# Gated attention and routed experts, two layers: an early table one step sooner, statistics, maxima and ramps reordered

**Profile.** How to read it: one execution, slowest core, us unless ns; L and a number is a source line. 1 busy time by engine, 2 the same in 40 slices (tenths; PEclk the granted TensorE clock), 3 DMA queues, 4 the chain that set the end, 5 groups by cost and what they waited for, 6 DMA issues and landing times.

```text
span 306.3 us, 8447 instructions
## 1 busy us (share of the span) xinstructions
PE 269.1 (88%) x2204; PEld 232.7 (76%) x2204; DVE 215.2 (70%) x1074; ACT 188.6 (62%) x602; POOL 182.1 (59%) x209
## 2 busy tenths in 40 slices
PE   7798799778869999999988899776999999999990
PEld 6566566556869989999987466453599999999990
DVE  3899698964487788888776486888768465655550
ACT  2768788532648778888823888683175656666640
POOL 6156888782637745555562348888756747555553
PEclk9999999965979999999999999999699999999997
DMA  7997100167538989988208201111887899888600
GB/s 202 341 408 291 42 30 31 39 221 221 150 101 249 285 244 275 275 220 253 96 22 229 69 1 41 48 52 57 275 276 193 239 275 281 258 247 285 199 23 0
DMA packets 39965, 53.97 MB, mean 176 GB/s; under 512 B 5707, under 2 KB 26321, under 8 KB 39664
## 3 DMA queue, kind: packets, MB, share of 16 engines
q1 hardware_dynamic: 35088, 43.94, 48.4%
q0 software_dynamic: 4544, 9.09, 8.2%
q10 hardware_dynamic: 288, 0.40, 0.5%
HBM read 43.00 MB, written 11.36 MB: 177 GB/s over the span
## 4 chain that ended last, share of the span: by engine, by line
PE 51%; DVE 16%; POOL 9%; issue 8%; ACT 5%; DMA 5%; SPq 3%; POOLq 1%; DVEq 0%; ACTq 0%
PE bank L1246 19%; PE pO L1257 19%; POOL sorted_rows L382 5%; DVE ROW L800 3%; PE bank L1234 3%; POOL ROW L371 3%; DMA rows<-sorted_rows 2%; PE pO L1119 2%; DVE bnB L690 2%; DMA sorted_rows<-ROW,slot 2%; PE bank L1063 2%; PE bank L1173 2%; ACT xn L484 2%; PE pO L1179 1%; DVE V L652 1%
## 5 line engine op out<-in xcount | busy, mean ns | idle before, releaser
L562 ACT ACTIVATE hT<-bank,stage 128x128 f32<-128x128 f32 x312 | 87.9, 364 | 33.2 <-PE bank L1246 33.2
L1246 PE MATMUL bank<-rT,stage 128*128 128x128 f32 x624 | 85.7, 282 | 0.3 <-DVE rT L951 0.3
L382 POOL DMA_INDIRECT sorted_rows<-ROW,slot x64 | 63.6, 993 | 33.2 <-issue 17.4
L1257 PE MATMUL pO<-W,hT 128*128 x624 | 82.8, 278 | 0.0
L1246 PEld LDWEIGHTS bank<-rT,stage 128*128 128x128 f32 x624 | 78.2, 197 | 1.1 <-DVE rT L951 0.5
L1257 PEld LDWEIGHTS pO<-W,hT 128*128 128x128 f32 x624 | 76.6, 194 | 0.0
L417 POOL DMA_INDIRECT out_dram<-ob,rows x39 | 38.0, 973 | 27.9 <-DVE ob L967 19.3
L417 POOL DMA_INDIRECT x_rows<-ob,rows x39 | 37.9, 971 | 27.3 <-DVE ob L976 19.5
L932 DVE TENSOR_SCALAR hat<-rows 128x128 f32<-128x128 f32 x78 | 27.3, 351 | 17.3 <-DMA rows<-sorted_rows 15.1
L570 ACT ACTIVATE x2b<-rows 128x128 f32<-128x128 f32 x39 | 19.3, 494 | 19.4 <-DVE ob L967 18.8
L371 POOL TENSOR_TENSOR ROW<-pinB,minus_half 128x8 f32<-128x8 f32 (+1 forms) x16 | 21.9, 1367 | 11.6 <-DVE pinB L736 11.5
(11 more groups left out here) (182 smaller groups left out, 426.6 us busy)
## 6 DMA issues: line engine op xcount, KB each, us to landing
stage<-in_EX_dram SPq DMA_DIRECT2D x78, 323.0 KB
rows<-sorted_rows SPq DMA_DIRECT2D x78, 72.0 KB
W<-in_W_dram SPq DMA_DIRECT2D x2, 2048.0 KB, 13.5
X<-x_rows SPq DMA_DIRECT2D x8, 276.0 KB, 5.2
X<-in_x_dram SPq DMA_DIRECT2D x8, 256.0 KB, 6.5
ctxT<-in_ctxT_dram SPq DMA_DIRECT2D x8, 256.0 KB, 6.7
sorted_rows<-pad_rows SPq DMA_DIRECT2D x18, 72.0 KB, 14.4
sorted_rows<-ROW,slot POOLq DMA_INDIRECT x64, 2.4
```

The source lines that it names most:

```text
L382: pool.indirect_dma_start(sorted_rows[l], bass.IndirectOffsetOnAxis(ap=slot[:, tt:tt + 1], axis=0), ROW[:, tt, :], None, bounds_check=DUMM ...
L562: ins = act.activation(hT[s % 3][:, part], pH[s % 3][:, part], func, bias=stage[s % NS][:, F + c:F + c + 1])
L1246: ins = pe.matmul(pH[s % 3][:, part], stage[s % NS][:, part], rT[s % 3][:, :], start=True, stop=True)
L1257: ins = pe.matmul(pO[:, s % 2, 0:D], hT[s % 3][:, c * P:(c + 1) * P], W2[l][:, bass.ds(experts[l][s] * F + c * P, P)], start=c == 0, stop= ...
```

**Timings so far.**

- time, median of 3 runs: 310.25 us (308.8 to 311.24)
- profiled execution: its own time, its span: 308.3 us, 306.3 us
- TensorE matmul busy: 269.1 us (88%)
- TensorE weight load busy: 232.7 us (76%)
- VectorE busy: 215.2 us (70%)
- ScalarE busy: 188.6 us (62%)
- GpSimd busy: 182.1 us (59%)
- chain that ended last: PE 51%, DVE 16%, POOL 9%, issue 8%, ACT 5%, DMA 5%

**Computes.**

```python
x = x + tanh(g_xattn[0]) * xattn0(layernorm(x), ctx, ctx)     # 64 sequences of 64 tokens, D = 128
x = x + tanh(g_ffn[0])   * ffn0(layernorm(x))                 # expert = argmax(x @ centroids.T), E = 8
x = x + tanh(g_xattn[1]) * xattn1(layernorm(x), ctx, ctx)
x = x + tanh(g_ffn[1])   * ffn1(layernorm(x))                 # expert = argmax(gates), E = 8
# ffn0: normalise, relu(x @ w1[e].T + b1[e]) @ w2[e].T + b2[e], gated by a sigmoid
# ffn1: gelu(x @ w1[e] + b1[e]) @ w2[e] + b2[e], times the best gate; hidden width 512
```

**Change tried.** The early table is made in the residual of group 5, not 6, and the SyncE engine loads eight stages, not four, before the first rows. In the first layer the statistics of groups 4 to 7 are spread over four steps, those of group 1 are begun before the gate columns, and the scatters are dealt out differently. The row maxima of the next group are taken between the second and the third row of the residual. Preparations for the second layer (prep_query, prep_mt, prep_key) move to the end of the first attention. The last batch's pick, slot, ranks and columns move ahead of the blocks, and TensorE gets more fillers in the last step and after the ranks.

```diff
@@ -47,9 +47,9 @@
     NB = len(BATCHES)
     BMAX = GT
     EARLY = 4
-    STATS = (((3, 4), (5,), (), (6,), (7,)), ((2, 3, 4), (5, 6), (7,)))
-    NS, NR, NO, NF = 8, 16, 8, 4
-    SCATTERS = (((3, 0),) * 5 + ((5, 0),), ((0, 2), (2, 1), (3, 1), (3, 1), (3, 1), (3, 0)))
+    STATS = (((3,), (4,), (5,), (6,), (7,)), ((2, 3, 4), (5, 6), (7,)))
+    NS, NR, NO, NF = 8, 16, 8, 8
+    SCATTERS = (((1, 0),) + ((3, 0),) * 4 + ((7, 0),), ((0, 2), (2, 1), (3, 1), (3, 1), (3, 1), (3, 0)))
     CHUNK = 13
     LATER = ST - CHUNK
     assert D == P and S * 2 == P and GT * TILES == P and ST % CHUNK == 0 and BATCHES[EARLY][1] - (E - 1) == CHUNK
@@ -390,13 +390,18 @@
                     pow_a(1, 1)
                 for i in range(G):
                     made = stats_in_step(l, i - 1)
-                    if made and (l == 0 or i > 1):
+                    if made and (l == 0 and i < 3 or l == 1 and i > 1):
                         pow_a(l, made[0], len(made))
                     if (l, i) == (1, 0):
                         pow_a(1, 2)
                         pow_a(1, 3, 2)
                     first, past = SCATTERS[l][i - 2] if i >= 2 else (0, 0)
-                    scatter_rows(l, gone, gone + first)
+                    if made and l == 0 and i >= 3:
+                        scatter_rows(0, gone, gone + 1)
+                        pow_a(0, made[0], len(made))
+                        scatter_rows(0, gone + 1, gone + first)
+                    else:
+                        scatter_rows(l, gone, gone + first)
                     if i >= 1:
                         pow_b(l, i - 1)
                     scatter_rows(l, gone + first, gone + first + past)
@@ -405,7 +410,7 @@
 
             def tail(l, gone):
                 early = BATCHES[EARLY][1]
-                middle = max(early, (NB - (1, 2)[l]) * GT)
+                middle = (early, early + GT)[l]
                 scatter_rows(l, gone, middle)
                 pow_b(l, NB - 1)
                 scatter_rows(l, middle, TILES)
@@ -511,8 +516,6 @@
                         tt = i * GT + j
                         act.activation(pr[i % 2][:, j, :], pS3[:, j, 0:S], ACT.Exp, bias=nmx[:, tt:tt + 1])
                     act.copy(xg[:, tiles_of(i), :], pS3[:, :, S:KW]).then_inc(s_exp, 1)
-                    if (l, i) == (0, 0):
-                        prep_key(1)
                     if i + 1 < G:
                         evict_k(l, i + 1)
                     act.wait_ge(s_PT, n(l, i))
@@ -537,6 +540,7 @@
             def next_gate():
                 tg = tanh_g[:, 1:2]
                 prep_value(1)
+                prep_key(1)
                 act.activation(biasx[1][:, 0:D], pack[1][:, BVROW:BVROW + D], ACT.Copy, scale=tg)
                 act.wait_ge(s_gc, 2)
                 act.copy(gc[1][:, :], pV[1][:, 16:16 + E]).then_inc(s_gcc, 1)
@@ -550,8 +554,8 @@
                 func = ACT.Relu if l == 0 else ACT.Gelu
                 if l == 0:
                     next_gate()
-                if l == 1:
-                    columns(1, NB - 1)
+                    columns(0, NB - 2)
+                columns(l, NB - 1)
                 for s in range(ST):
                     at = l * ST + s
                     act.wait_ge(s_h, at + 1)
@@ -569,10 +573,6 @@
                             act.wait_ge(s_add, s - 1)
                         act.activation(x2b[s % 2][:, :], r[:, 0:D], ACT.Identity, bias=r[:, C3:C3 + 1],
                                        scale=r[:, C2:C2 + 1]).then_inc(s_x2, 1)
-                    if (l, s) == (0, 0):
-                        columns(0, NB - 2)
-                    if (l, s) == (0, 3):
-                        columns(0, NB - 1)
 
             attention(0)
             mlp(0)
@@ -612,6 +612,7 @@
 
             def gate_norm():
 
+                dve.wait_ge(s_pack[1], 16)
                 dve.tensor_tensor(wsq[0:R, :], pack[1][0:R, GATE:GATE + E], pack[1][0:R, GATE:GATE + E], ALU.mult
                                   ).then_inc(s_wsq, 1)
 
@@ -659,9 +660,18 @@
                 if l == 1:
                     dve.tensor_scalar(pinA[:, tiles_of(g)], X[:, tiles_of(g), XV], EPS, None, ALU.add).then_inc(s_stA, 1)
                     return
+                after(part_stats_a(g))
+                whole_stats_a(g)
+
+            def part_stats_a(g):
+
+                dve.wait_ge(s_x[g], 16)
                 for tt in range(g * GT, (g + 1) * GT):
                     ins = dve.bn_stats(bnA[:, tt, :], X[:, tt, 0:D])
-                link(ins)
+                return mark(ins)
+
+            def whole_stats_a(g):
+
                 for tt in range(g * GT, (g + 1) * GT):
                     ins = dve.bn_aggr(mvA[:, tt, :], bnA[:, tt, :])
                 link(ins)
@@ -784,6 +794,10 @@
                 link(dve.reciprocal(grec[:, sl], gsum[:, sl]))
                 dve.tensor_scalar(ROW[:, sl, C4], grec[:, sl], tanh_g[:, 3:4], None, ALU.mult).then_inc(s_cols, 1)
 
+            def row_max(l, g):
+                dve.wait_ge(s_S, n(l, g))
+                dve.reduce_max(nmx[:, tiles_of(g)], pS3[:, :, 0:S], X_AXIS, negate=True).then_inc(s_max, 1)
+
             def residual(l, i, table):
 
                 part = tiles_of(i)
@@ -808,6 +822,8 @@
                     after(made)
                     made = mark(dve.tensor_copy(full[:, :], full_i[:, :]))
                 row(1)
+                if i + 1 < G:
+                    row_max(l, i + 1)
                 if table:
                     after(made)
                     ends = mark(dve.tensor_tensor_scan(fend[:, :], ones[0:1, 0:E], full[:, :], 0.0, ALU.mult, ALU.add))
@@ -868,14 +884,14 @@
                 prep_query(0)
                 prep_center()
                 stats_a(0, 0)
+                second = part_stats_a(1)
                 gate_columns()
                 shift_a(0, 0)
+                after(second)
+                whole_stats_a(1)
                 value_bias()
-                stats_a(0, 1)
                 shift_a(0, 1)
-                prep_query(1)
                 gate_norm()
-                evict_v(0, 0)
 
             def attention(l):
                 if l == 0:
@@ -893,22 +909,23 @@
                     evict_v(1, G - 2)
                     evict_v(1, G - 1)
                     shift_a(1, 1)
+                row_max(l, 0)
+                if l == 0:
+                    evict_v(0, 0)
                 for i in range(G):
-                    dve.wait_ge(s_S, n(l, i))
-                    dve.reduce_max(nmx[:, tiles_of(i)], pS3[:, :, 0:S], X_AXIS, negate=True).then_inc(s_max, 1)
                     b = batch_after(i - 1)
                     if b is not None:
                         route_pick(l, b, b - 1 if l == 1 and b >= 1 else None)
                     if (l, i) == (0, 0):
+                        stats_a(0, 2)
                         gate_floor()
-                        stats_a(0, 2)
                         stats_a(0, 3)
                         shift_a(0, 2)
                     if l == 0 and i + 1 < G:
                         evict_v(0, i + 1)
                     if b is not None:
                         route_slot(l, b)
-                        if b == EARLY + 2:
+                        if b == EARLY + 1:
                             early_taken(l)
                     if l == 0 and 0 < i < G - 2:
                         shift_a(0, i + 2)
@@ -921,7 +938,9 @@
                         gate_scale()
                     if b is not None and (l, b) != (0, NB - 2):
                         route_columns(l, b)
-                    residual(l, i, b == EARLY + 1)
+                    if (l, i) == (0, G - 1):
+                        prep_query(1)
+                    residual(l, i, b == EARLY)
 
             def make_hat(l, s):
                 at = l * ST + s
@@ -975,8 +994,10 @@
                     after(part_of_out[s])
                     dve.bn_aggr(ob[s % NO][:, XM:XM + 2], bnO[s % 2][:, :]).then_inc(s_out, 1)
 
-                if l == 1:
-                    route_pick(1, NB - 1, NB - 2)
+                route_pick(l, NB - 1, NB - 2 if l == 1 else None)
+                if l == 0:
+                    route_columns(0, NB - 2)
+                route_slot(l, NB - 1)
                 for i in range(-4, ST + 1):
                     if i + 4 < ST:
                         make_hat(l, i + 4)
@@ -986,20 +1007,13 @@
                         out_stats(i - 2)
                     if 0 <= i - 1:
                         make_out(i - 1)
-                    if i == -2 and l == 0:
-                        route_columns(0, NB - 2)
-                        route_pick(0, NB - 1)
-                    if i == -3 and l == 1:
-                        route_columns(1, NB - 1)
-                    if i == 0:
-                        route_slot(l, NB - 1)
+                    if i == -3:
+                        route_columns(l, NB - 1)
+                    if i == -1:
+                        later_counts(l)
                     if i == 1:
-                        if l == 0:
```

(25 more changed lines are left out.)

**Effect.** Change in run time: -3.8%.

The kernel went from 310.13 us to 297.82 us (medians of 10 runs each); the ratio is 0.962, with a 95% interval of 0.958 to 0.965. The profiled execution of after took 296.46 us, its span is 294.4 us, 11.9 us less than the 306.3 us of before.

The account below looks back on a forecast made before the run. The prediction saw gains only at the two ramps between attention and expert products, TensorE being nearly full in the products. It summed 2.9 + 2 + 3 + 2 = 9.9 us, about 300.5 us, and predicted 301 us, range 295.5 to 307 us.

Parts of the forecast that it names:

- I take back half, 3 us: After the first block, first layer: of 3.2 us idle and some 2.9 us low clock, routing and ranks done earlier regain 3 us.
- GpSimd begins its row of scatters some 2 us sooner: First-layer ramp: fewer statistics in the first group and one scatter ahead of the first power start GpSimd's scatters 2 us sooner.
- The landing should fall to about 2.4 us: First-layer ramp: last early scatter lands in about 2.4 us instead of 5.30, stage loads being mostly over; gain 2.9 us.
- 2 us net: Second-layer ramp: maxima inside the residual and two more fillers spare the 2.89 us pause; ranks' wait gives part back.
- strongest way to the other side: Both ramps: ranks wait with TensorE idle, clock falls, four fillers cost 5 us each time, 314 us; slower overall given 0.07.

**Why the prediction was right, and where its sum was not.**

The direction and the size were right (9.9 us by the sum, which leaves 300.4 us and not quite the 300.5 us that were written; 301 us predicted, 297.8 us measured, 12.3 us less than before), and the gain came at the ramps between attention and expert blocks, as predicted. That the total came so close is partly luck: three of the four terms were too large and one far too small, and the errors nearly cancelled. Where the sum had 2.9, 2, 3 and 2 us, the profiles show 2.0, 0.1, 8.8 and 0.9 us.

- **Main cause.** The largest part of the gain, about half, comes from the order of the routing work on the last batch (its pick, slot, ranks and columns, and the power that GpSimd takes for it, an elementwise x to the minus one half) at the first ramp. With that order put back alone, the kernel after took 303.4 us, 6.3 us of the 12.3 us; with that order alone put into the kernel before, it took 302.9 us beside 309.2 us. The mechanism: in before the input of GpSimd's power was ready at 77.26 us, but the power stood behind scatters of other rows, the last four of which began only at 78.48 us, and ran at 83.35 us; VectorE waited for it 3.53 us ahead of the next block's hat (its normalised rows), TensorE idled 2.74 us and then ran the next products at half its clock (1.95 us instead of 1.06). Taking the power four scatters sooner, one constant, gave 3.9 us by itself. Of the rest, the earlier table with eight stages was worth 4.2 us when it was taken back, and the first layer's new fillers 2.3 us, though there the two intervals overlap.

- **"I take back half, 3 us" of the first blocks' loss: mis-sized.** The prediction saw 3.2 us of idle time and some 2.9 us of low clock between 73 and 90 us and halved them, without asking what caused them. The blocks of the first layer gave 8.8 us (83.31 to 74.51). The pause had one cause, visible in the timeline of before, and taking it away took the second low clock with it; the low clock at the entry went with the new fillers (without them the blocks took 76.82 us, 2.3 us more), though they do not secure it alone: with the late table and four stages the same fillers ran and the first products still took 2.04 us; and the last 0.7 us of idle time, between 102.85 and 112.85 us, had not been counted.

- **"GpSimd begins its row of scatters some 2 us sooner": it did, and it brought nothing at the end.** The first scatter went from 27.43 to 25.32 us, the twentieth, on which the blocks wait, from 63.95 to 63.81 us. The new plan leaves seven scatters to the last step instead of five, and ahead of them GpSimd waited 1.59 us for VectorE's input to a power, behind the table that was now made in the residual just before (0.48 us with the late table). The step that failed here was to carry a lead at the beginning to the end of a row that is paced by another engine.

- **"The landing should fall to about 2.4 us", for the last early scatter: right in kind.** It fell from 5.30 to 3.33 us, 2.0 instead of 2.9 us, and with it the entry of the blocks came 2.2 us sooner. That the earlier table pays for this is not shown: with the late table and four stages again the landing took 4.42 us, but the scatter was issued 1.27 us sooner, and the blocks began only 0.15 us later; and with the early table and eight stages kept, other changes alone moved the landing between 2.35 and 3.33 us. The whole kernel was 4.2 us slower with the late table and four stages, of which the profile explains 2.1 us, most of it as lower clock.

- **"2 us net" at the second ramp: about 0.9 us.** The pause of 2.89 us and the slow fillers went, and 1.4 us of the attention with them, but TensorE now waits 2.60 us for the last one-hot ahead of the ranks and enters the blocks at half clock, and the rest of the span is 0.5 us longer. The prediction named this price, but put four fillers behind those ranks; in the second layer there is one, the four are in the first. Its strongest way to the other side, ranks that wait at both ramps and fillers that cost 5 us each time, came at the second ramp alone and without the 5 us; at the first the ranks waited for nothing, and the four fillers took 3.68 us at the full clock. The row maxima inside the residual, which were to help spare the pause, did not count: with the maxima put back behind the residual the kernel took 297.6 us, and the new fillers still stood in the place of the pause.

In before, products took 1.95 us behind the pause of 2.74 us; with the old order put back, 1.92 us behind one of 3.06 us; in after, 2.08 us behind one of 2.60 us; 1.06 us is usual. The Trainium skill, "TensorE: Matmul & The Clock Gate", section "HAM oscillation — how this bites in real kernels", tells of a kernel whose matmuls wait for DMA: the clock is gated again in that wait, and the next group of matmuls starts cold. The traces here agree in part: half clock follows the pauses, but not always at once. With the old order put back the first products behind the pause took 1.48 us, and in after the ranks and a filler ran first, from 208.38 to 209.81 us, at a granted clock of 1.00.

**What to carry to other kernels.**

A pause among steady blocks should be followed to the instruction that ends it, and from there to what stands ahead of that instruction in its engine's program: here a 1.70 us operation, ready at 77.26 us, ran at 83.35 us because transfers that it did not need were listed ahead of it, four of them not yet ready to go. On TensorE that pause cost twice, once as 2.74 us of idle time and once as half clock behind it. A head start at the beginning of a chain is worth only what is left of it at the end, so the time should be taken from the last link that others wait for.

**What was not expected of the hardware.**

The landing of one scatter of 128 rows, the last early one, took 5.30 us in before, 4.42 us in the kernel after with the late table and four stages, 3.33 us in after, and 2.35 us in the kernel after with the old order, which has the same table and stages as after; the issue on GpSimd took 0.97 us each time. The longer landings stand where the stage loads were issued later (from 62.48 us in before, 58.76 us with the late table, 52.98 us in after), but 3.33 and 2.35 us differ without that, and no run varied the loads alone. The same fillers (two records of 512 columns) took 1.10 us at 208.70 us in after, and the first products of a block, 0.69 us after those ended, ran at half clock (2.08 us). The granted clock was 1.00 from 200 to 210.2 us and 0.71 from there to 216 us: it fell late, behind the fillers that followed the 2.60 us pause, not within the pause.
